# Graph attention edge stage: scores with the attention weights stationary, maxima scanned along 384 consecutive edges

## The edit

Block position (p, j) now holds edge 128 j + p, so a chunk is 128 consecutive edges and a quarter of a block 384. `setup` stores the edge lists turned this way, and a copy of the destinations as floats scaled by 1e30. `hotT` is made by VectorE by comparing a row of destinations, broadcast to 128 partitions by DMA, with the node of each partition; the turn by TensorE and the copy by ScalarE are gone. The scores have the attention weights stationary, 32 columns of them for each of four column groups, and `s` moves, 384 edges to a group; the linear part of the scores is turned into the same PSUM region by three transposes. VectorE scans the scores there, 384 elements to a row (quarter, head). `psz` has three banks instead of two, and the work within a slot is reordered. The right side's linear part is no longer computed or stored.

```diff
@@ setup (new work)
+            act.wait_ge(ends_in, 4 * 16)
+            for i in range(2):
+                act.copy(ends_f[:, i, 0:FULL, :], ends_i[:, i, 0:FULL, :]).then_inc(ends_made, 1)
...
+                for t in range(FULL):
+                    pe.transpose(pst[:, i, P * t:P * t + P], ends_f[:, i, t, :], s_ident[:])
...
+            sp.dma_start(src_t[:, :], turned_i[:]).then_inc(turned_out, 16)
+            sp.dma_start(dst_t[:, :], turned_f[:]).then_inc(turned_out, 16)
@@ edges: loads of a block
-                sp.dma_start(dsti[:, r, :], dstv[one(which(k, extra)), :, :].rearrange("o p j -> p (o j)")).then_inc(win_in[r], 16)
+                sp.dma_start(dstt[:, r, :], dsttv[one(which(k, extra)), :, :].rearrange("o p j -> p (o j)")).then_inc(win_in[r], 16)
+                sp.dma_start(dstb[:, r, :], dstv[one(which(k, extra)), :].to_broadcast([P, BLOCK])).then_inc(win_in[r], 16)
...
+            def load_order(k, r, extra):
+                for q in range(Q):
+                    sp.dma_start(dst4[LW * q:LW * q + HEADS, r, :], farv[one(which(k, extra)), q, :].to_broadcast([HEADS, QB])).then_inc(d4_in[r], 16)
@@ edges: VectorE
+            def make_turned(k, r, g0, g1):
...
+                for g in range(g0, g1):
+                    dve.tensor_scalar(hotT[:, r, 512 * g:512 * g + 512], dstb[:, r, 512 * g:512 * g + 512],
+                                      basep[:, r, 0:1], None, ALU.is_equal).then_inc(hott_made, 1)
...
-                    dve.tensor_tensor(e_sb[:, qb, :, :], xl[:, qb, :, D:XW], ps_e.rearrange("p (c h) -> p c h", h=HEADS), ALU.add).then_inc(e_copied, 1)
+                    dve.wait_ge(e_made, k)
+                    dve.wait_ge(reset_made, k)
+                    dve.tensor_tensor_scan(runmax[:], reset[:, 0:QB], pss[:, 0:QB], NEG, ALU.add, ALU.max).then_inc(scanned, 1)
+                    dve.wait_ge(scanned, k)
+                    dve.scalar_tensor_tensor(out=lastmax[:], in0=reset[:, 1:QB + 1], scalar=0.0, in1=runmax[:], op0=ALU.is_lt, op1=ALU.mult).then_inc(fm_made, 1)
@@ edges: ScalarE
-                    act.copy(hotT[:, r, 512 * g:512 * g + 512], psot[:, g, :]).then_inc(ot_copied, 1)
+                    act.copy(e_hs[:], pss[:, 0:QB]).then_inc(e_kept, 1)
...
+                    act.copy(lin[:, :, :, 0:HEADS].rearrange("p j q h -> p q j h"), of_chunks(xl[:, r, :, D:XW])).then_inc(lin_kept, 1)
@@ edges: TensorE
-                    for c_ in range(4):
-                        last = pe.transpose(psot[:, g, P * c_:P * c_ + P], hot[:, r, 4 * g + c_, :], identr[:])
...
-                    for c_ in range(2 * half, 2 * half + 2):
-                        j = 4 * g + c_
-                        for h in range(2):
-                            last = pe.matmul(ps_e[:, HEADS * j:HEADS * j + HEADS], s[:, h, P * j:P * j + P], att_sb[:, h, :], start=h == 0, stop=h == 1)
+                    for j in range(QC):
+                        pe.matmul(pss[:, P * j:P * j + P], lin[:, j, :, :].rearrange("p q x -> p (q x)"), ident[:], is_transpose=True, start=j == 0, stop=False, skip_group_check=True)
+                    pe.wait_ge(s_made, 6 * k)
+                    for h in range(2):
+                        for q in range(Q):
+                            last = pe.matmul(pss[LW * q:LW * q + LW, 0:QB], att_sb[:, h, :], s[:, h, QB * q:QB * q + QB], start=False, stop=h == 1, skip_group_check=True)
+                    last.then_inc(e_made, 1)
```

More of the change, by code:

```diff
@@ L41 @@
 SW = HEADS * HS + HEADS
+LW = 32
 XW = D + HEADS
+Q = 4
+QB = BLOCK // Q
+QC = C // Q
+CHUNKS = PADDED // P
+KEPT = {}
 class Semaphores:
@@ L95, in _ @@
                 sp.dma_start(fi[:, 1, :], ends[:, :, BLOCK - 1]).then_inc(loaded, 16)
+            for i, a in ((0, src_pad), (1, dst_pad)):
+                sp.dma_start(ends_i[:, i, 0:FULL, :], a[0:FULL * P * P].rearrange("(t p e) -> p t e", p=P, e=P)).then_inc(ends_in, 16)
+                sp.dma_start(ends_i[0:REST, i, FULL, :], a[FULL * P * P:PADDED].rearrange("(p e) -> p e", e=P)).then_inc(ends_in, 16)
             sp.wait_ge(v, 8)
@@ L108, in _ @@
             sp.wait_ge(done, 6 * 16)
+            sp.wait_ge(turned_out, 4 * 16)
+        @block.scalar
+        def _(act):
+            act.wait_ge(ends_in, 4 * 16)
+            for i in range(2):
+                act.copy(ends_f[:, i, 0:FULL, :], ends_i[:, i, 0:FULL, :]).then_inc(ends_made, 1)
+                act.copy(ends_f[0:REST, i, FULL, :], ends_i[0:REST, i, FULL, :]).then_inc(ends_made, 1)
+            act.wait_ge(ends_made, 4)
+            act.mul(scaled[:, 0:FULL, :], ends_f[:, 1, 0:FULL, :], -NEG).then_inc(scaled_made, 1)
+            act.mul(scaled[0:REST, FULL, :], ends_f[0:REST, 1, FULL, :], -NEG).then_inc(scaled_made, 1)
+            for i, t in ((0, turned_i), (1, turned_f)):
+                act.wait_ge(ends_turned, i + 1)
+                for b in range(4):
+                    cs = slice(512 * b, min(512 * b + 512, CHUNKS))
+                    act.copy(t[:, cs], pst[:, i, cs]).then_inc(turned_made, 1)
+        @block.tensor
+        def _(pe):
+            pe.wait_ge(s_id, 1)
+            for i in range(2):
+                pe.wait_ge(ends_made, 2 * i + 2)
+                for t in range(FULL):
+                    pe.transpose(pst[:, i, P * t:P * t + P], ends_f[:, i, t, :], s_ident[:])
+                pe.transpose(pst[:, i, P * FULL:P * FULL + REST], ends_f[0:REST, i, FULL, :], s_ident[0:REST, 0:REST]).then_inc(ends_turned, 1)
         @block.vector
@@ L179, in edges @@
-        st = sb("st", [P, RING, SW]); new = sb("new", [P, RING, SW]); mn = sb("mn", [P, HEADS]); dd = sb("dd", [P, 2, HEADS]); ab = sb("ab", [P, 2, HEADS])
+        att_sb = sb("att_sb", [P, 2, LW])
+        e_hs = sb("e_hs", [P, QB]); lin = sb("lin", [P, QC, Q, LW])
+        dst4 = sb("dst4", [P, RING, QB]); reset = sb("reset", [P, QB + 1]); runmax = sb("runmax", [P, QB]); lastmax = sb("lastmax", [P, QB])
+        rh = sb("rh", [P, C, 3, HEADS + 1], BF16); rrest = sb("rrest", [P, C, HEADS]); hotb = sb("hotb", [P, RING, C, P], BF16); mh = sb("mh", [P, 3, HEADS], BF16); mrest = sb("mrest", [P, HEADS]); hotTb = sb("hotTb", [P, RING, C * P], BF16); vsum = sb("vsum", [P, Q, HEADS]); mback = sb("mback", [P, C * HEADS]); pen = sb("pen", [P, Q]); vs = sb("vs", [P, Q, HEADS])
@@ L180, in edges @@
+        m = sb("m", [P, RING, HEADS]); d = sb("d", [P, C, HEADS]); dm = sb("dm", [P, C, HEADS])
+        st = sb("st", [P, RING, SW]); new = sb("new", [P, RING, SW]); dd = sb("dd", [P, 2, HEADS]); ab = sb("ab", [P, 2, HEADS])
         t2 = sb("t2", [P, HEADS * HS]); ones_and_zeros = sb("ones_and_zeros", [P, C, 3])
-        ident = sb("ident2", [P, P]); identr = sb("identr", [P, P], F32R); ones = sb("ones2", [P, P]); iota = sb("iota2", [P, P])
+        ident = sb("ident2", [P, P]); ones = sb("ones2", [P, P]); iota = sb("iota2", [P, P])
@@ L182, in edges @@
         tab = sb("tab", [1, 2, BLOCKS + EXTRA + 1], I32)
[L183 to L188, removed]
+        psz = ps("psz", [P, 3, 512]); pss = ps("pss", [P, 512]); pse = ps("pse", [P, 512]); psf = ps("psf", [P, 512]); psv = ps("psv", [P, 512]); psa = ps("psa", [P, 512])
@@ new lines, in edges @@
+        by_group = lambda t: t[:, 0:QB].rearrange("p (j q x) -> p q j x", j=QC, q=Q)[:, :, :, 0:HEADS]
+        of_chunks = lambda t: t.rearrange("p (q j) h -> p q j h", q=Q)
+        ps_v = psv[:, 0:Q * 3 * (HEADS + 1)].rearrange("p (q s h) -> p q s h", q=Q, s=3); ps_m = psv[:, P:P + C * 3 * HEADS].rearrange("p (c s h) -> p c s h", c=C, s=3)
+        idx_in = ring("idx_in"); win_in = ring("win_in"); d4_in = ring("d4_in"); st_in = ring("st_in"); xl_in = [[sem(f"xl_in{r}_{g}") for g in range(G)] for r in range(RING)]; stored = ring("stored")
@@ L195, in edges, with nothing @@
+        v_made = sem("v_made"); pen_made = sem("pen_made"); vs_made = sem("vs_made"); m_made = sem("m_made"); me_made = sem("me_made"); d_made = sem("d_made"); dm_made = sem("dm_made"); p_made = sem("p_made"); px_made = sem("px_made")
         a_made = sem("a_made"); mn_made = sem("mn_made"); dd_made = sem("dd_made"); ab_made = sem("ab_made"); new_part = sem("new_part"); t2_made = sem("t2_made"); new_made = sem("new_made")
         block = ctx.enter_context(nc.Block())
+        def nothing(k0):
+            pass
@@ L254, in run, with slot @@
                     load_idx(k0 + k, k, extra)
-                for k in range(2):
+                for k in range(3):
                     load_window(k0 + k, k, extra)
+                    load_order(k0 + k, k, extra)
                 load_state(k0, 0)
-                def slot(k, r, u, a, b, c, ahead_idx=True, ahead_win=True):
+                def slot(k, r, u, a, b, c, ahead_idx=True, ahead_win=True, ahead_order=True):
                     if ahead_idx:
@@ L266, in slot @@
                     if ahead_win:
[L267 to L273, removed]
+                        sp.wait_ge(hott_made, 3 * k + 3)
+                        settle()
+                        load_window(k + 3, r, extra)
```

(177 more changed lines are left out.)

147 lines of the change are left out of this document (72 added, 75 removed).

## The program it belongs to

```python
x_l = (x @ Wl + bl).reshape(N, HEADS, OUT_DIM)
x_r = (x @ Wr + br).reshape(N, HEADS, OUT_DIM)
s = jax.nn.leaky_relu(x_l[src] + x_r[dst], NEG_SLOPE)      # NEG_SLOPE = 0.2
e = jnp.einsum('ehd,hd->eh', s, att)
m = jax.ops.segment_max(e, dst, num_segments=N)
p = jnp.exp(e - m[dst])
denom = jax.ops.segment_sum(p, dst, num_segments=N)
alpha = p / denom[dst]
msg = alpha[:, :, None] * x_l[src]
out = jax.ops.segment_sum(msg, dst, num_segments=N)
```

## Where the time went without the edit

| engine | busy us | share of the span |
|---|---|---|
| TensorE, matmul (PE) | 3705.5 | 93% |
| TensorE, weight load (PEld) | 2987.5 | 75% |
| VectorE (DVE) | 2525.6 | 63% |
| GpSimd (POOL) | 2196.8 | 55% |
| ScalarE (ACT) | 1707.1 | 43% |

### One profiled run, no edit

The page is one execution under the profiler, slowest core; times in us unless marked ns, Lnnn a source line. Parts: engine busy times, 40 slices in busy tenths (PEclk is TensorE's granted clock), DMA queues, the critical chain, the costliest instruction groups (busy, mean ns, idle before and its releaser), DMA issues. The chain is left out here.

```text
span 3986.7 us, 86473 instructions
## 1 busy us (share of the span) xinstructions
PE 3705.5 (93%) x26099; PEld 2987.5 (75%) x26100; DVE 2525.6 (63%) x7425; ACT 1707.1 (43%) x3025; POOL 2196.8 (55%) x2106
## 2 busy tenths in 40 slices
PE   7849999999999999999999999999599999779998
PEld 3418888888888888888888888887244444368887
DVE  8955676676676676676676676676577777412222
ACT  1104444444444444444444444443366666522222
POOL 5637666666666666666666666663122222234443
PEclk9978999999999999999999999999799999889999
DMA  8854444444444444444444444444455556356664
GB/s 255 285 169 118 109 112 108 109 112 108 110 112 108 109 112 108 109 112 108 109 112 108 109 112 107 109 112 68 135 181 191 178 178 198 105 160 181 179 181 139
DMA packets 376949, 540.63 MB, mean 136 GB/s; under 512 B 103834, under 2 KB 280243, under 8 KB 376733
## 3 DMA queue, kind: packets, MB, share of 16 engines
q0 software_dynamic: 101376, 296.04, 27.5%
q1 hardware_dynamic: 275517, 243.92, 20.1%
HBM read 387.92 MB, written 154.71 MB: 136 GB/s over the span
## 5 line engine op out<-in xcount | busy, mean ns | idle before, releaser
L317 POOL DMA_INDIRECT xl<-xl_d,idx x1584 | 1668.2, 1053 | 790.9 <-issue 443.5
L468 ACT ACTIVATE s<-psz 128x512 f32<-128x512 f32 x792 | 473.4, 598 | 1133.7 <-PE psz L537 1132.6
L555 PE MATMUL psa<-px,hot 128*128 128x264 f32 x3168 | 839.5, 402 | 5.2 <-DVE px L443 5.2
L548 PEld LDWEIGHTS pss<-att_sb,s 128*128 128x128 f32 x6336 | 772.6, 192 | 11.7 <-ACT s L468 1.1
L548 PE MATMUL pss<-att_sb,s 128*128 128x8 f32 x6336 | 763.5, 247 | 0.7 <-ACT s L468 0.7
L555 PEld LDWEIGHTS psa<-px,hot 128*128 128x128 f32 x3168 | 564.4, 191 | 75.5 <-DVE px L443 5.3
L535 PE MATMUL psz<-hotT,xrp 128*128 128x512 f32 x1584 | 583.4, 449 | 25.2 <-ACT hotT L459 14.7
L537 PEld LDWEIGHTS psz<-ident,xl 128*128 128x128 f32 x3168 | 396.6, 141 | 108.6 <-issue 1.4
L537 PE MATMUL psz<-ident,xl 128*128 128x128 f32 x3168 | 477.0, 273 | 0.0
L443 DVE TENSOR_TENSOR px<-xl,px 128x1536 f32<-128x1536 f32 x264 | 451.3, 1750 | 1.3 <-ACT px L493 1.3
L1492 PE MATMUL x_psy<-wd,x_hT 128*128 x1680 | 398.2, 380 | 0.1
(11 more groups left out here) (235 smaller groups left out, 5083.1 us busy)
## 6 DMA issues: line engine op xcount, KB each, us to landing
H_d<-hrow SPq DMA_DIRECT2D x50, 1024.0 KB, 4.3
xl<-xl_d,idx POOLq DMA_INDIRECT x1584
st<-st_d SPq DMA_DIRECT2D x132, 136.0 KB, 2.2
st_d<-new SPq DMA_DIRECT2D x132, 136.0 KB, 1.9
xrw<-xr_d SPq DMA_DIRECT2D x132, 132.0 KB
n_st<-st_d SPq DMA_DIRECT2D x25, 544.0 KB, 6.1
x_row<-routed_d SPq DMA_DIRECT2D x105, 129.0 KB, 2.9
xl_d<-lr SPq DMA_DIRECT2D x25, 528.0 KB
```

The source lines that it names most:

```text
L317: pool.indirect_dma_start(xl[:, r, j, :], None, xl_d[:, :], bass.IndirectOffsetOnAxis(idx[:, r, j:j + 1], 0)).then_inc(xl_in[r][j // 4], 16)
L468: act.activation(s[:, h, 512 * g:512 * g + 512], psz[:, h, :], ACT.Relu, scale=0.8).then_inc(s_made, 1)
L548: last = pe.matmul(ps_e[:, HEADS * j:HEADS * j + HEADS], s[:, h, P * j:P * j + P], att_sb[:, h, :], start=h == 0, stop=h == 1)
L555: last = pe.matmul(psa[:, 0:HEADS * HS], hot[:, qc, j, :].bitcast(F32), px[:, qc, j, :, :].rearrange("p h f -> p (h f)"), start=j == 0, st ...
```

## Timing with the edit

Run time went down by 6.1%.

The changed kernel took 3751.36 us (median of 4, 3741.57 to 3755.61), the kernel before 3991.52 us beside it: a ratio of 0.939, 95% interval 0.9375 to 0.9414. The profiled execution took 3749.66 us, its span is 3747.9 us.

A forecast was written before the change was run, and what follows sets the result against it. TensorE was taken to bound the edge stage at 18.7 us per block; its work falls to 15.2, and an imperfectly hidden chain makes 16.0. Saving 2.7 us in 132 blocks, 356 us, less a few for setup, gives 3640 us, range 3510 to 3830.

The forecast's parts named there:

- TensorE sets the pace before: Edge stage of the old kernel: TensorE is busy 2236 of 2260 us, 18.7 us for each of 121 blocks.
- The four column groups overlap, about 2 us instead of 5.4: New scores on TensorE: 16 passes cost 5.4 us in sequence, 1.4 us four together; about 2 us taken.
- No row here shows it yet: No cited profile row yet showed matmuls in distinct column groups overlapping, which the Trainium skill puts at 2.38 times for three.
- If the column groups run one after another, 18.6 us per block and half a microsecond of new waits, 4060 us: Strongest way to slower: TensorE stays at 18.6 us per block, new waits come 132 times; slower had chance 0.10.
- 15.2 us of TensorE work per block: Edge stage after the change: 18.7 - 6.2 for scores and turns + 0.7 transposes + 2 new scores.
- VectorE up to 14.7 us busy per block: Edge stage: from 13.0 us, VectorE gains turned one-hot comparisons, longer scan, wider reset and masking, less about 1.5 us.
- The chain between TensorE and VectorE cannot hide and makes it 16.0 us: Edge stage: scan, transposes, ScalarE copy and sums cannot hide fully between the two engines, so 16.0 us per block.
- the bound of GpSimd: Edge stage: GpSimd, which issues the gathers, is busy 12.6 us per block.
- The broadcast stays hidden behind the DMA engines: Edge stage: broadcasting 0.8 MB per block goes to DMA engines that are 41% busy and should stay hidden.
- The longer setup costs a few: Setup ahead of the edge stage: its extra length costs a few us against the 356 us saved.

## Review

### Why the prediction was right, and what it mis-sized

The main cause: scoring with the attention weights stationary in four column groups, and making the turned one-hot on VectorE, shortened TensorE's work, which had set the pace of the edge stage, until GpSimd's issue of gathers set it. A block went from 18.69 us, with TensorE busy 99%, to 17.04 us, which is twelve gathers of 1.112 us and twelve gaps of 0.305 us. From the first to the last of the 132 blocks that is 217 us of the 239 us by which the span fell.

- The direction and the range were right: 3751.36 us was measured, 3640 us forecast with a range of 3510 to 3830 us. The forecast gain was 352 us, the measured one 240 us.
- "TensorE sets the pace before": right. It was busy 99% of the stage, and with nine of twelve gathers per block the kernel before took 3988.81 us against 3989.41 us.
- "The four column groups overlap, about 2 us instead of 5.4": right in kind. The 16 passes occupy 1.42 us. With the same passes widened to 128 columns, so that they follow each other, they occupy 4.87 us (0.304 us per pass, not 0.34), TensorE is busy 99.8% again, and the kernel took 3886.36 us. In column groups four passes start within 0.02 us of each other, at full width one every 0.32 us. The Trainium skill, "TensorE: Matmul & The Clock Gate", Part 3, has matmuls in distinct column groups overlap, 2.38 times for three of them; this trace agrees, 3.4 times for four (4.87 / 1.42).
- "No row here shows it yet" held for the rows that were picked out, but not for the trace of the kernel before. Its expert stage already puts the expert logits into four column groups, eight passes of 128 columns in 0.36 us, 0.045 us each; the full-width turns of 128 columns behind them take 0.12 us each (the next work starts at 3450.64 us):

```profile
3449.79 0.42 PE L1307 MATMUL psl<-H,wg 128*32 128x128 f32 x8
3450.15 0.66 PE L1297 MATMUL pst<-n_ident,H 128*128 128x128 f32 x4
```

- "If the column groups run one after another, 18.6 us per block and half a microsecond of new waits, 4060 us": too slow a price for that case. With the passes one after another a block took 17.99 us and TensorE hardly waited.
- What the column groups did not bring: with the passes at full width a block took 17.99 us, 0.70 us less than before, though the scores then cost 4.87 us as the old ones did. Of this, 0.54 us is work of TensorE (busy 17.95 us per block instead of 18.49) and 0.17 us its idle time. The dropped turns (1.27 us) less six added transposes (three take 0.32 us) would give 0.6 us, an estimate from the timelines. The turns, the third bank of `psz` and the new order were not tried alone.
- "15.2 us of TensorE work per block": slightly high. With the gathers cut to nine of twelve a block of the changed kernel took 14.74 us, and TensorE was busy 99% and waited for no rows.
- "VectorE up to 14.7 us busy per block": an upper bound that held, 13.7 us were measured (1594 of 1980 us, at 17.04 us per block).
- "The chain between TensorE and VectorE cannot hide and makes it 16.0 us": wrong. That chain allows 14.74 us: with nine of twelve gathers the changed kernel took 3446.99 us, in one run. The 0.8 us put on for this chain brought the forecast nearer to the measured 17.04 us for a wrong reason; that much of its closeness is luck.
- The step that failed is the bound of GpSimd, put at 12.6 us per block. That was its busy time; the 0.3 us between one gather and the next were left out, though the profile of the kernel before lists them as idle, ended by "issue" (420 to 2680 us):

```profile
L317 POOL DMA_INDIRECT xl<-xl_d,idx x1451 | 1531.2, 1055 | 729.6 <-issue 405.2 <-DVE px L443 324.4
```

Twelve gaps of 0.305 us are 3.7 us. With the 1.055 us that a gather took before, the floor was already about 16.3 us, above the 15.2 us of TensorE, and it was never weighed as the next limit. After the change it was 17.0 us, and that is the block. This is why running the passes of the scores four at a time, 3.45 us less of them, brought only 0.95 us per block (17.99 to 17.04).

- Nor did the prediction see that this floor would rise. Before, GpSimd waited for VectorE's product in each of 121 blocks, 324 us of 2260 us in all, and so missed most of it. After the change GpSimd never waits, the whole product runs beside its gathers, and one of 0.95 us then lasts 1.8 to 2.4 us and the next 1.4 us. With the product cut to a quarter the mean gather fell from 1.112 to 1.003 us and the kernel took 3592.05 us, 159 us less.
- "The broadcast stays hidden behind the DMA engines": right. Without it the kernel took 3738.67 us, 0.3% less, and the gathers stayed at 1.110 us. With rows of half the length it took 3764.82 us, and a gather 1.125 us. It is the number of gathers that counts, not their bytes.
- "The longer setup costs a few": from the projection's last store to the first scan the kernel takes 12 us longer (85.8 us instead of 73.4). But that store comes 34 us earlier, which the sum left out, so the first scan comes 22 us earlier. In the projection the product with the attention weights is 256 columns wide instead of 512 (1296 to 756 ns on GpSimd), and its reduction on VectorE went from 677 to 410 ns, 100 times each. That they are the cause was read from the traces, and not tried alone.

### What to carry to other kernels

Here the engine that issues gathers was bound by the distance from one issue to the next (1.42 us), not by its busy time (1.11 us): multiply start-to-start by the count before calling such an engine slack. Before a change frees the engine that sets the pace, list the floor of every other one in the same stage with its gaps; the gain ends at the highest of them. A matmul with few stationary columns can be put into column groups by where its output starts; here four of them overlapped, in fp32 (16 passes in 1.42 us instead of 4.87).

### What the runs showed of the hardware

- A gather of 128 rows takes 0.95 us on GpSimd (median 947 ns) with 0.30 us to the next, with rows of 1056 bytes and of 528 bytes alike.
- VectorE's product of two tensors in SBUF holds a gather up, from 0.95 us to 1.82 us, and to 2.43 us where the two begin nearly together (1201.11 and 1201.24 us). The Trainium skill, "SBUF — State Buffer", Who interferes with whom, says that a VectorE instruction with two SBUF inputs contends with a GpSimd instruction that reads SBUF; the trace agrees. The same list tells of a probe in which `tensor_tensor` did not stall DMA issued from GpSimd; for these gathers, whose indices lie in SBUF, the measurement says otherwise, and decides. That the reading of the indices is where the two meet was not tried.
- After a wait of 3.36 us for rows TensorE's granted clock fell to its lower level of 1.2 GHz (0.50 of 2.4 GHz) from 1526.5 to 1529.9 us, and the scores there occupied 2.07 us instead of 1.42. Before that and afterwards it was at 2.4 GHz (1.00); a mean of 0.63 is a stretch with some of either level:

```profile
1516.00:1522.80 6.80, 6.80 (x51) 5.58 (x48) 6.25 (x20) 3.50 (x6) 5.03 (x6) 1.00 0.60 146
1522.80:1526.00 3.20, 0.03 (x1) 0.00 (x0) 3.20 (x3) 0.76 (x2) 2.59 (x3) 1.00 0.93 290
1526.00:1528.00 2.00, 1.81 (x7) 1.57 (x8) 0.42 (x1) 0.00 (x0) 1.70 (x2) 0.63 0.52 152
1528.00:1530.60 2.60, 2.60 (x20) 0.80 (x18) 0.00 (x0) 0.00 (x0) 1.99 (x3) 0.63 0.62 153
1526.50:1529.90 3.40, 3.40 (x21) 1.96 (x23) 0.00 (x0) 0.00 (x0) 2.63 (x3) 0.50 0.46 108
1530.60:1533.00 2.40, 2.40 (x18) 2.05 (x15) 2.14 (x7) 1.79 (x4) 1.79 (x3) 1.00 0.46 120
```
